# Where the last output tiles of a cross-attention are turned and projected

## The edit

In step 4 of the last batch the output rows of batches 4 and 5 (tile 2) are turned by a new job ("ot", 2); their product with Wo and the statistics of the norm are a job ("wo", 2) of step 6. The tail keeps tile 3 alone, and its turning, keys and key-value products are ordered anew, tile 2 before tile 3. In step 7 the last pair's values come before the second half of the queries, which is no longer split over two steps. Spins go from 4, 4 and 6 to 3 in one place. Helpers turn and split one tile in one bank.

```diff
-                 6: [("q2", 0)], 7: [("q2", 1)]}
+                 6: [("q2", 0), ("wo", 2)], 7: [("q2", 1)]}
...
             if final and g == NP - 1:
-                return jobs + [pv]
+                return [pv] + jobs
+            if final and g == 4:
+                return jobs[:1] + [TURN, ROW] + jobs[1:] + [EXP, pv, ("ot", 2)]
...
+        def ot_of_tile(t, bank):
+
+            for hf in range(2):
+                for b in range(2):
+                    mm = nc.tensor.transpose(bank[:, (2 * hf + b) * P:(2 * hf + b + 1) * P],
+                                             o_all[:, 2 * t + b, hf * P:(hf + 1) * P], ident)
+            return mm
...
-            spin(banks[:, 0, :], 4)
             pe.wait_ge(ring_free, N0_LAST + n_final - 2)
             kv(0)
-            spin(banks[:, 0, :], 6)
+            pe.wait_ge(o_ok, B * NP)
+            ot_of_tile(3, banks[:, 0, :]).then_inc(ot_full, 1)
             pe.wait_ge(ring_free, N0_LAST + n_final)
-            pe.wait_ge(o_ok, B * NP)
-            for i in range(2):
-                ot_transposes(1, i, banks[:, i, :]).then_inc(ot_full, 1)
             kv(1)
-            for i in range(2):
-                pe.wait_ge(ot_ok, i + 1)
-                mm = ot_by_wo(2, banks[:, 2, :], i)
-            mm.then_inc(wo_full, 1)
+            rows_turned(2)
+            pe.wait_ge(ot_ok, 1)
             ot_by_wo(3, banks[:, 3, :]).then_inc(wo_full, 1)
+            keys_of(2)
             kv(2)
             kv(3)
-            for t in (2, 3):
-                pe.wait_ge(xn_ok, TT + t + 1)
-                rows_to_zt(t, banks[:, t, :]).then_inc(zt_full, 1)
+            rows_turned(3)
             numerators(0)
-            for t in (2, 3):
-                pe.wait_ge(zt_ok, t - 1)
-                zt_by(w_slots[1], t, banks[:, t, :]).then_inc(k_full, 1)
+            keys_of(3)
...
+        def ot_tile_low(t, bank):
+            v = bank.rearrange("p (h b s q) -> p h b s q", h=2, b=2, s=2)
+            o = slice(t * P, (t + 1) * P)
+            for hf in range(2):
+                for s in range(2):
+                    d = nc.vector.scalar_tensor_tensor(ot_lo[:, hf, s, o].rearrange("p (b q) -> p b q", b=2), v[:, hf, :, s, :],
+                                                       bvs[:, hf, s:s + 1], ot_hi[:, hf, s, o].rearrange("p (b q) -> p b q", b=2),
+                                                       ALU.add, ALU.subtract)
+            return d
...
+            norm_rows(dve, 2, TT + 2)
+            dve.wait_ge(ot_hi_ok, 1)
+            ot_tile_low(3, banks[:, 0, :]).then_inc(ot_ok, 1)
             for i in range(2):
                 feature(dve, 2 + i, phi_q[:, 2 * i:2 * i + 2, 0:256])
...
             block_diagonal(0)
             block_diagonal(1)
-            norm_all((2, 3), TT, 0, 1.0 / WS ** 2)
-            block_diagonal(2)
-            zt_lows((2, 3), lambda t: t, 0)
-            block_diagonal(3)
-            attention_rows(0)
+            zt_lows((2,), lambda t: t, 0)
+            dve.wait_ge(wo_full, 1)
+            add_rows(3, banks[:, 3, :], 1.0 / WS ** 2).then_inc(x_ok, 1)
+            dve.wait_ge(x_ok, 1)
+            norm_stats(dve, 3, TT + 3)
+            norm_rows(dve, 3, TT + 3)
...
             keys_in(2)
+            block_diagonal(2)
+            zt_lows((3,), lambda t: t, 1)
+            block_diagonal(3)
+            attention_rows(0)
             keys_in(3)
...
-                        if final and job == ("pv", NP - 2):
-                            pe.wait_ge(ring_free, n0 + (n + 1 - RING + 1))
-                            queries(0, 1, ring[:, (n + 1) % RING, :], columns=(0,))
                         pe.wait_ge(ring_free, n0 + (n - RING + 1))
                         if job[0] == "pv" and final and g == NP - 1:
+                            spin(ring[:, n % RING, :], 3)
                             mm = pair_values(job[1], ring[:, n % RING, :], pe)
                         elif job[0] == "pv":
-                            if final and g == NP - 2:
-                                spin(ring[:, n % RING, :], 4)
```

More of the change, by code:

```diff
@@ L452, in tail_pool @@
             nc.gpsimd.tensor_tensor(wg_hl[:, 1], wg_raw, wg_hl[:, 0], ALU.subtract).then_inc(wg_ok, 1)
-            for n in (TT + 2, TT + 3):
-                norm_rstd(pool, n)
+            norm_rstd(pool, TT + 3)
             pool.wait_ge(xn_ok, 2 * TT)
@@ L487, in ot_by_wo, with queries @@
                             hf != 1, hf != 0)
-        def queries(tp, i, bank, between=None, columns=(0, 1)):
+        def queries(tp, i, bank, between=None):
             s = slice(tp * 256, tp * 256 + 256)
-            for c in (2 * i + j for j in columns):
+            for c in (2 * i, 2 * i + 1):
                 mm = split_mm(bank[:, (c % 2) * 256:(c % 2) * 256 + 256],
@@ L502, in final_job_tensor @@
             if kind == "ot":
+                if i == 2:
+                    pe.wait_ge(o_ok, 6 * NP)
+                    return ot_of_tile(2, dst)
                 pe.wait_ge(o_ok, B * NP // 2)
@@ L508, in final_job_tensor @@
                     pe.wait_ge(ring_free, after_final(("ot", 1)))
+                elif i == 2:
+                    pe.wait_ge(ring_free, after_final(("ot", 2)))
                 return ot_by_wo(i, dst)
@@ L514, in final_job_tensor @@
                 pe.wait_ge(lo2_ok, 4)
-                return queries(0, i, dst, between, (1,) if i else (0, 1))
+                return queries(0, i, dst, between)
             pe.wait_ge(lo2_ok, 2 if kind == "kk" else 3)
@@ L518, in final_job_tensor, with kv_bank @@
             return zt_by(w_slots[1 if kind == "kk" else 2], i, dst, between)
+        def kv_bank(b):
+            return ODD + 2 * ((b + 1) % 2)
         def tail_tensor(pe):
@@ L529, in kv @@
                 for c in range(KD):
-                    mm = nc.tensor.matmul(banks[:, ODD + 2 * (b % 2) + c // 2, (c % 2) * (P + 1):(c % 2 + 1) * (P + 1)],
+                    mm = nc.tensor.matmul(banks[:, kv_bank(b) + c // 2, (c % 2) * (P + 1):(c % 2 + 1) * (P + 1)],
                                           phi_k[r:r + 64, t, c * P:(c + 1) * P], v_aug[t][r:r + 64, c, :], start=True, stop=True)
@@ L549, in numerators, with rows_turned, keys_of @@
                 mm.then_inc(f_full, 1)
-            assert n_final % RING == 0
-            spin(banks[:, 0, :], 4)
+            assert n_final % RING == 2
             pe.wait_ge(ring_free, N0_LAST + n_final - 2)
             kv(0)
-            spin(banks[:, 0, :], 6)
+            pe.wait_ge(o_ok, B * NP)
+            ot_of_tile(3, banks[:, 0, :]).then_inc(ot_full, 1)
             pe.wait_ge(ring_free, N0_LAST + n_final)
-            pe.wait_ge(o_ok, B * NP)
-            for i in range(2):
-                ot_transposes(1, i, banks[:, i, :]).then_inc(ot_full, 1)
             kv(1)
-            for i in range(2):
-                pe.wait_ge(ot_ok, i + 1)
-                mm = ot_by_wo(2, banks[:, 2, :], i)
-            mm.then_inc(wo_full, 1)
+            def rows_turned(t):
+                pe.wait_ge(xn_ok, TT + t + 1)
+                rows_to_zt(t, banks[:, t, :]).then_inc(zt_full, 1)
+            def keys_of(t):
+                pe.wait_ge(zt_ok, t - 1)
+                zt_by(w_slots[1], t, banks[:, t, :]).then_inc(k_full, 1)
+            rows_turned(2)
+            pe.wait_ge(ot_ok, 1)
             ot_by_wo(3, banks[:, 3, :]).then_inc(wo_full, 1)
+            keys_of(2)
             kv(2)
             kv(3)
-            for t in (2, 3):
-                pe.wait_ge(xn_ok, TT + t + 1)
-                rows_to_zt(t, banks[:, t, :]).then_inc(zt_full, 1)
+            rows_turned(3)
             numerators(0)
-            for t in (2, 3):
-                pe.wait_ge(zt_ok, t - 1)
-                zt_by(w_slots[1], t, banks[:, t, :]).then_inc(k_full, 1)
+            keys_of(3)
             pe.wait_ge(bd_ok, 4)
@@ L618, in tail_tensor @@
             pe.wait_ge(wg_ok, 3)
-            pe.wait_ge(x_ok, 2 + TT)
+            pe.wait_ge(x_ok, 1 + TT)
             for t in range(TT):
@@ L658, in ot_high, with ot_tile_high @@
             return a
+        def ot_tile_high(t, bank):
+            v = bank.rearrange("p (h b s q) -> p h b s q", h=2, b=2, s=2)
+            for hf in range(2):
+                for s in range(2):
+                    a = nc.scalar.activation(ot_hi[:, hf, s, t * P:(t + 1) * P].rearrange("p (b q) -> p b q", b=2),
+                                             v[:, hf, :, s, :], ACT.Identity, bias=bvs[:, hf, s:s + 1])
+            return a
         def zt_high(t, bank):
@@ L667, in tail_scalar @@
         def tail_scalar(act):
[L668 to L672, removed]
+            act.wait_ge(ot_full, 1)
+            ot_tile_high(3, banks[:, 0, :]).then_inc(ot_hi_ok, 1)
             n = 0
@@ L677, in tail_scalar @@
                 n += 1
+                if t == 2:
+                    scale_stage(act, SPLIT + 1)
+                    scaled_hi(act, SPLIT + 1)
             for m in range(4, 8):
@@ L771, in tail_vector @@
```

(33 more changed lines are left out.)

## What the kernel has to compute

```python
def xattn(x, ctx):                     # softmax cross-attention, 64 queries on 1601 keys
    q, k, v = x @ Wq.T + bq, ctx @ Wk.T + bk, ctx @ Wv.T + bv
    attn = softmax(einsum('bihd,bjhd->bhij', q, k) * SCALE)
    return einsum('bhij,bjhd->bihd', attn, v).reshape(B, NQ, 512) @ Wo.T + bo

def attn(x):                           # linear attention, feature map elu + 1
    Q, K, V = fm(x @ Wq2.T + bq2), fm(x @ Wk2.T + bk2), x @ Wv2.T + bv2
    KV, K_sum = einsum('bshd,bshe->bhde', K, V), K.sum(1)
    Z = 1 / (einsum('bshd,bhd->bsh', Q, K_sum) + 1e-6)
    return einsum('bshd,bhde,bsh->bshe', Q, KV, Z).reshape(b, s, 512) @ Wo2.T + bo2

def ffn(x):                            # 8 experts, the two best of each row weighted
    ...
x = x + xattn(layernorm(x), ctx)
x = x + attn(layernorm(x))
x = x + ffn(layernorm(x))
```

## Where the time went without the edit

| | before |
|---|---|
| time, median of 3 runs (lowest, highest) | 721.89 us (721.32, 724.1) |
| profiled execution: time, span | 721.76 us, 719.6 us |
| PE busy over the span | 703.3 us, 98% |
| DVE, ACT, POOL busy over the span | 554.1, 477.9, 311.4 us |
| busy in 564 to 576 us, of 12 us | PE 10.91, DVE 10.79, ACT 9.43 |
| busy in 576 to 592 us, of 16 us | PE 14.59, DVE 12.71, ACT 8.57 |
| busy in 592 to 608 us, of 16 us | PE 16.00, DVE 14.74, ACT 3.53 |
| granted TensorE clock in all these windows | 1.00 |

### Its profile

The page is one execution under the profiler, slowest core; times in us unless marked ns, Lnnn a source line. Parts: engine busy times, 40 slices in busy tenths (PEclk is TensorE's granted clock), DMA queues, the critical chain, the costliest instruction groups (busy, mean ns, idle before and its releaser), DMA issues.

```text
span 719.6 us, 18045 instructions
## 1 busy us (share of the span) xinstructions
PE 703.3 (98%) x7503; PEld 530.6 (74%) x7503; DVE 554.1 (77%) x904; ACT 477.9 (66%) x731; POOL 311.4 (43%) x117
## 2 busy tenths in 40 slices
PE   8999999999999999999999999989998999999998
PEld 3687888888888888888888888877866656654443
DVE  7767877878787887878787877879888988875552
ACT  5558778867887888788778778878857743121120
POOL 2007635755754574467347635743423426200000
PEclk9999999999999999999999999999999999999999
DMA  8533374345347334633643473464442203103301
GB/s 321 178 72 93 82 231 102 93 109 180 71 88 229 90 91 93 214 71 77 197 105 82 91 222 90 101 172 123 135 129 65 65 15 117 59 2 117 118 0 58
DMA packets 41183, 81.78 MB, mean 114 GB/s; under 512 B 21616, under 2 KB 21744, under 8 KB 39440
## 3 DMA queue, kind: packets, MB, share of 16 engines
q1 hardware_dynamic: 41104, 80.66, 40.5%
HBM read 38.38 MB, written 1.05 MB: 55 GB/s over the span
## 4 chain that ended last, share of the span: by engine, by line
PE 82%; DVE 9%; SPq 4%; ACT 2%; issue 2%; DMA 2%; POOL 0%; POOLq 0%
PE banks L331 66%; PE banks L1116 6%; PE banks L1145 6%; SPq L365 2%; DVE probs L1443 1%; DVE tile_mx L1431 1%; PE banks L1124 1%; SPq L354 1%; PE banks L547 1%; PE banks L1129 1%; DMA kv_mem<-kst 1%; DMA cst<-in_consts 1%; DVE kv_mem L1424 1%; PE banks L467 1%; PE banks L530 1%
## 5 line engine op out<-in xcount | busy, mean ns | idle before, releaser
L1053 POOL TENSOR_TENSOR pp<-probs,pp 124x1664 f16<-124x1664 f32 x63 | 210.8, 3346 | 270.4 <-ACT pp L1301 270.4
L331 PE MATMUL banks<-wkv_hi,ctx_hi 128*124 128x256 f16 (+1 forms) x624 | 171.8, 275 | 0.0
L331 PE MATMUL banks<-wkv_hi,ctx_lo 128*124 128x256 f16 (+1 forms) x624 | 170.1, 273 | 0.0
L331 PE MATMUL banks<-wkv_lo,ctx_hi 128*124 128x256 f16 (+1 forms) x624 | 170.1, 273 | 0.0
L1431 DVE TENSOR_REDUCE tile_mx<-banks 124x128 f32<-124x1664 f32 x64 | 121.0, 1890 | 48.3 <-PE banks L1116 48.3
L331 PE MATMUL banks<-ctx_hi,wkv_hi 128*128 128x403 f16 x384 | 128.6, 335 | 0.4 <-DVE q_all L1523 0.4
L331 PE MATMUL banks<-ctx_hi,wkv_lo 128*128 128x403 f16 x384 | 128.4, 334 | 0.0
L331 PE MATMUL banks<-ctx_lo,wkv_hi 128*128 128x403 f16 x384 | 128.4, 334 | 0.0
L1443 DVE TENSOR_TENSOR probs<-banks,mx_row 124x1664 f32<-124x1664 f32 x63 | 118.3, 1878 | 2.2 <-ACT mx_row L1292 1.6
L1305 ACT ACTIVATE probs<-probs 124x1664 f32<-124x1664 f32 x63 | 100.2, 1591 | 18.9 <-DVE probs L1443 18.7
L1301 ACT CAST pp<-probs 124x1664 f16<-124x1664 f32 x63 | 99.3, 1577 | 0.0
(11 more groups left out here) (179 smaller groups left out, 1044.8 us busy)
## 6 DMA issues: line engine op xcount, KB each, us to landing
ctx_raw<-in_ctxt SPq DMA_DIRECT2D x24, 806.0 KB, 6.2
kv_mem<-kst SPq DMA_DIRECT2D x192, 100.8 KB, 2.2
kv_mem<-zt_hi SPq DMA_DIRECT2D x128, 100.8 KB, 2.2
ctx_raw<-in_we SPq DMA_DIRECT2D x8, 1024.0 KB, 4.9
kv_mem<-zt_lo SPq DMA_DIRECT2D x64, 100.8 KB, 2.2
q<-q_all SPq DMA_DIRECT2D x96, 16.0 KB, 1.9
xs<-in_x SPq DMA_DIRECT2D x4, 256.0 KB, 4.0
kv_mem<-in_wq SPq DMA_DIRECT2D x4, 256.0 KB, 6.0
```

The source lines that it names most:

```text
L331: mm = nc.tensor.matmul(dst, (lh, ll)[a], (rh, rl)[b], start=first and i == 0, stop=last and i == n - 1)
L1053: nc.gpsimd.tensor_tensor(p_lo, pair_of(n), p_hi, ALU.subtract).then_inc(p_lo_ok, 1)
```

## A guess before measuring

TensorE was taken as nearly full, losing time to spins and short waits behind VectorE. A gain of 3.6 us less 1.5 and 1.0 left about 1.1 us: 720.7 us, range 718.0 to 723.2.

## Measured

Run time went up by 0.73%.

The time went from 722.05 to 728.02 us (medians of 6 runs each, which spread from 721.32 to 724.1 and from 727.47 to 728.56). The ratio is 1.0073, with a 95% interval of 1.0061 to 1.0086; the quotient of the two medians is 1.0083, inside that interval. The profiled span is 726.0 us against 719.6.

A forecast was written before the change was run, and what follows sets the result against it.

The forecast's parts named there:

- the sum: Whole forecast: 3.6 us gained at most, less 1.5 for later maxima and 1.0 in the tail, about 1.1 us.
- 2.7 us of spins can go: TensorE, last three steps and tail: of 3.4 us of spins, 3 spins or about 0.7 us stay.
- VectorE's later chain: VectorE, last pair: maxima and probabilities come about 1.5 us later, and TensorE waits that much longer.
- the low halves of a tile: VectorE, between subtraction and maxima: splitting the turned tile, estimated at 1.0 us with pieces of 128 columns.
- tile 2's sum and statistics: VectorE, ahead of the last output: about 1.7 us of work, mostly covered by the queries on TensorE.
- The moved work: Tile 2's product in step 6 and last queries behind the last pair's values take the place of spins.
- the normalisation waits: TensorE's waits for a normalised tile go, a gain of 0.7 to 1.1 us.
- 3.6 us at most: Upper limit of the gain on TensorE, from removed spins and the normalisation wait together.
- a gain made before 592 us would stay: From 592 us the chain of waits runs almost wholly on TensorE, so an earlier gain should last.
- The slower way that was named: VectorE delays add up uncovered, TensorE waits 4 to 6 us more, later steps shift: 726 us.

## Review

### Why the prediction was wrong

The forecast was 720.7 us, a gain of about 1 us, with a range of 718.0 to 723.2 us. Measured were 728.02 us against 722.05, so it missed in sign and range, and what came is the outcome that it held least likely (slower by over 0.5%, 0.06).

**The main cause was a wait that the sum put at nothing.** For the tail the prediction counted about 1 us in all: the product of tile 3 and the keys of tile 2 would each wait for a low half. Those waits measured 0.73 us and none (0.65 us where the product ran at full clock). For the keys of tile 3 it had no term, and there the loss was. A minimum on VectorE (float32, SBUF to SBUF) was blocked by a subtraction on GpSimd and took 3.80 us in place of 0.43, and the change had put the low half of tile 3's turned rows behind it. TensorE waited 2.63 us for that half and then ran its keys at a granted clock of 0.59. With VectorE's order alone changed, so that the low half comes first, 4.3 of the lost 6.3 us came back (179.64 in place of 183.92 us from the first of the last four reductions to maxima to the end), and the time was 723.25 us beside 722.48 for the kernel before. With GpSimd's subtraction held back until the minimum was done it was 723.68 us. With the wait only filled by 12 spins 1.6 us came back in the trace, so that much of the 4.3 us was the low clock behind the wait and the rest the wait. The kernel before had the same blocked minimum, 2.88 us long, with nothing urgent behind it. The prediction read VectorE's queue for the work in it and not for what can stretch it, nor who waits behind the stretched piece.

**"2.7 us of spins can go" failed too.** The 14 spins before stood mostly where TensorE had to wait in any case. With 3 left in their place, there were waits of 0.54, 0.87, 1.31 and 0.73 us, 3.45 us in all, between 573 and 586 us, where the kernel before had 1.12 us idle (0.80 and 0.32) from 571 to 582 us. So the waits grew by 2.3 us where 2.7 us of spins had gone, and in the profiled run the clock fell to 0.50 from 584 to 590.5 us: 12 matmuls took 5.26 us in place of 2.75. Ten spins put back in the last two of these waits gave 2.0 us in the trace from the same mark to the end, and 1.7 us on top of the changed order. The times bear that out only in part: 1.35 us with overlapping intervals, and 0.16 us on top of the changed order. The prediction had no term for the clock at all. The Trainium skill describes, on "TensorE: Matmul & The Clock Gate", section "What's actually happening", two clocks of 1.2 and 2.4 GHz, chosen by how busy the engine has lately been. The traces agree on the two levels and on the direction. They add that the fall is not certain: in the trace with GpSimd's subtraction later, waits of 1.30 and 1.15 us passed at full clock.

**VectorE's later chain** was forecast right in kind. The last pair's maxima came 1.2 us later where 1.5 were forecast, and the low halves of a tile took 1.12 us where 1.0 was estimated. That the queries would cover tile 2's sum and statistics was too hopeful: TensorE still waited 1.31 us for the last output.

**The moved work** did what was forecast as far as the trace shows: the normalisation waits of 0.73 and 0.34 us are gone, and work of the tail fills step 6. No run measured its worth by itself. With both losses taken out, by the changed order and the ten spins, all gains and the longer chain together come to about nothing, where 1 us had been forecast: 177.96 us from the mark against 177.64, ratio 1.0003 (0.9987 to 1.002). The forecast's own terms, 2.7 us of spins and 0.7 to 1.1 us of waits, add up to 3.8 us and not to "3.6 us at most"; that slip is too small to matter.

**That a gain made before 592 us would stay** to the end held, for the loss: from the end of the keys of tile 3 to the end of the kernel it is 719.6 - 597.6 = 122.0 us before and 726.0 - 603.9 = 122.1 us after.

**The slower way that was named** gave 726 us by VectorE's delays adding up uncovered. The size was near by luck, as the cause was another: reordering the same work gave two thirds of the loss back.

What decides whether the clock falls in front of tile 3's product stays open. The last two of the four waits stood unfilled in four traces; it fell in three of them (the change, the one with spins only in front of tile 3's keys, the one with VectorE's order alone) and not in the fourth, with GpSimd's subtraction later. In the three traces with these waits filled by spins it did not fall there, though the first two waits, 0.54 and 0.87 us, stood in all seven.

### What to carry to other kernels

Before an operation is moved behind another on VectorE, look at how long that other one really takes in the trace: one that is stretched by GpSimd is harmless until someone waits behind it. Spins that fill a wait on TensorE are no cost to be saved. Count the wait under them, and if they go, put real work in the same place; left empty, such waits were followed by a low clock in three of four traces here. When work is moved out of the tail to an earlier step, check each wait of the tail again: here the keys of tile 3, which had had tile 2's keys ahead of them, came to wait 2.63 us for their low half.

### What the runs showed of the hardware that was not expected

- A float32 minimum of 128x512 from SBUF to SBUF took 0.43 us alone, and 2.88, 3.80, 3.79, 3.81 and 2.55 us beside GpSimd subtractions of 4.1 us that had begun before it; each time it ended 0.28 or 0.29 us after the subtraction. GpSimd's own time hardly grew (4.06 to 4.20 us).
- What is lost depends on how much of the subtraction is left: where the minimum began 0.42 us before the subtraction's end it took 0.70 us, and again it ended 0.28 us after it.
- The granted clock fell to 0.50 after short idle stretches in a stage that was otherwise busy. In the change the last one ahead of the fall was of 1.31 us, ended at 581.9 us; the fall came just before 584 us, while TensorE worked, and not in the wait. The wait of 0.73 us lay behind the fall and did not cause it.
